# Cross-attention block with an MLP on one core: the squares of two early pieces spread over the middle of the attention stage

## The chip, the cores and the metric

One core of a Trainium2 chip runs the whole program. The metric is the device time of one execution in microseconds (us). Three executions of the kernel before took 258.02, 258.16 and 257.67 us, so the median is 258.02 us.

## What is computed

`x` has 128 sequences of 64 rows with 128 features, and so has the context. In short (all norms over the 128 features):

```python
def prob(x):
    x = tanh(x) * 0.499 + 0.5
    return clip(x / (sum(x) + 1e-8), 1e-8)
q = layernorm(x); v = ctx
qp, kp = prob(q), prob(v)
sid = einsum('bnd,bmd->bnm', qp - kp, log(qp) - log(kp))
attn = softmax(-sid / D ** 0.5)
f = (v - attn @ v) @ W_diff.T + b_diff + q
h = layernorm(f) * ln_g + ln_b
out = layernorm(gelu(h @ W1.T + b1) @ W2.T + b2 + f) * ln_g + ln_b
x = x + out
x = x + (fp8(layernorm(x)) @ fp8(Wf).T + bf)
```

The change is about the layernorm that turns `f` into `h`, for the first eight of the 64 row tiles.

## The kernel before, in words

A tile is 128 rows of 128 features, and there are T = 64 of them. A piece is four tiles (512 columns); the last four tiles are two pieces of two, so `pairs` and `pieces` have NA = NP = 17 members, numbered 0 to 16. All five engines run their own instruction streams, written out by hand with semaphores, in three stages:

- **Stage one** (to about 64 us) loads, takes tanh and the sums, and forms `v @ W_diff.T` (PV) and the first part of F.
- **Stage two** is `phase2`, steps 0 to 18, of which each engine's code has its own version. `at(0)`, `at(1)` and `at(2)` are the pieces that a step handles at three depths. In step n, with piece n: DVE (VectorE) forms diff (L852) and the log ratio (L860), and PE (TensorE) turns both (L1097, L1103). With piece n-1: ACT (ScalarE) copies the two turned blocks out of PSUM (L612 "dT", L614 "lT") and PE multiplies them (L1085, "S"). With piece n-2: ACT takes Exp (L597, E), PE multiplies with PV (L1070, "ep"), and DVE takes a reciprocal (L874) and updates F (L880). ACT also does Ln of piece n (L587) and `kparts` of piece n+1 (L577). POOL (GpSimd) takes one tile in four of the diff and log-ratio work.
- **Stage three** is `phase3`, one step per piece: the MLP (L1043 to L1045 and L1052 on PE, Gelu L563 on ACT), the second layernorm, the residual and the fp8 matmul.

F is complete for a piece once L880 has passed over it, and `f_half` counts half pieces. For stage three a piece needs the variance of F (F has mean zero by construction), so `squares` (L565) runs four ACTIVATE Square with an accumulated sum, each followed by an ACTIVATION_READ_ACCUMULATOR, both recorded as L568. The variance becomes a factor RSTDF either by POOL (`norm_power`, L476 add and L478 power, two pieces at a time) or, for the first EARLY = 2 pieces, by ACT with Ln (L623) and Exp (L626). Then DVE's `take_h` (L838) writes h, PE's `turn_h` (L1033) transposes it into PSUM, ACT's `upper_half` (L557) and DVE's `lower_half` (L843) split it into two parts, and PE's `mlp1` (L1043 to L1045) starts on it.

Where this stands for pieces 0 and 1, in the kernel before: ACT does the four squares, Ln and Exp of piece 0 at the end of step 15 and those of piece 1 at the end of step 16 (L619 to L627). DVE does `take_h(pieces[0])` in step 16 behind the log ratio (L864) and `lower_half(pieces[0])` at the start of the `at(2)` part of step 17 (L868). PE turns h of piece 0 at the start of step 17 (L1060), multiplies with it at the end of step 17 (`mlp1(pieces[0], 0)` and `1`, L1088) and in step 18. ACT loads Gelu's table in step 18 behind the last Exp (L600). POOL's first work of stage three, the accumulating DMA that adds b2 to F of piece 0 (`add_b2`, L410), waits for that h, and behind it stands the quantisation of Wf (L426 to L438).

## Time and profile before

| | |
|---|---|
| median of three executions | 258.02 us (257.67 to 258.16) |
| the profiled execution, its own time | 258.79 us |
| its span | 256.9 us |
| PE busy | 208.1 us (81%) |
| DVE busy | 222.6 us (87%) |
| ACT busy | 217.6 us (85%) |
| POOL busy | 190.3 us (74%) |
| granted TensorE clock, mean | 0.937 |

The span runs from the first to the last instruction of the profiled execution; the 1.9 us between it and 258.79 lie around it. A busy share is an average over stages with different limits, so what an edit is worth has to be read at its place: here the last steps of stage two and the first of stage three, between 116 and 134 us. In the rows below a number in brackets such as [0.30 <-PE bank L1103] is the idle time of the engine just before the instruction, and what ended it.

### The profile page before, as it was taken

To read this page: it belongs to the slowest core of one execution; us is meant where nothing else is said; L and a number is where in the kernel's file an instruction comes from. 1 tells how busy PE (TensorE), PEld (TensorE's weight loads), DVE (VectorE), ACT (ScalarE), POOL (GpSimd) and SP (SyncE) were. 2 spreads that over 40 slices of the span, in tenths; PEclk is the share of its full clock that TensorE was granted. 3 is DMA by queue.
4 is the path that set the end of the run, shared out by engine and by line. 5 is a ranking of instruction groups with operands and counts; after the bars stand their busy time and mean duration, and the time that the engine had idled before them with its cause. 6 is when DMAs were issued, how large, how long until landed. Compare 5 with 4: busy or idle time off the path is not lost.

```text
span 256.9 us, 5935 instructions
## 1 busy us (share of the span) xinstructions
PE 208.1 (81%) x1727; PEld 177.8 (69%) x1727; DVE 222.6 (87%) x835; ACT 217.6 (85%) x782; POOL 190.3 (74%) x253
## 2 busy tenths in 40 slices
PE   2678695655399888986899999999999999998621
PEld 1656584434287666665699999889999999888610
DVE  1999999998879999999633889999999999999983
ACT  4499999998889999988997889988888777876672
POOL 2477656765799999992878496969869698666773
PEclk9997889997569999999999999999999999999955
DMA  5677554540000000000307388698878999987614
GB/s 130 193 218 197 163 153 134 158 125 0 3 0 3 0 3 3 1 3 4 41 0 88 37 106 104 112 149 130 125 124 124 144 113 133 136 130 113 100 41 124
DMA packets 50816, 23.52 MB, mean 92 GB/s; under 512 B 9312, under 2 KB 50656, under 8 KB 50784
## 3 DMA queue, kind: packets, MB, share of 16 engines
q0 software_dynamic: 15856, 7.87, 27.5%
q1 hardware_dynamic: 34496, 15.08, 21.7%
q10 hardware_dynamic: 432, 0.20, 0.4%
q8 instruction: 14, 0.23, 0.4%
q14 instruction: 18, 0.15, 0.2%
HBM read 9.37 MB, written 4.19 MB: 53 GB/s over the span
## 4 chain that ended last, share of the span: by engine, by line
POOL 27%; DVE 24%; ACT 21%; issue 13%; PE 10%; DMA 3%; SPq 0%; POOLq 0%; DVEq 0%; ACTq 0%
POOL F L410 8%; ACT TQK L525 6%; POOL xrstd L452 6%; ACT TQK L541 6%; DVE LN_c L860 5%; POOL orstd L445 5%; DVE q_c L852 5%; POOL F L466 5%; DVE F L880 5%; PE bank L1052 3%; DMA LN_c<-in_ctx_dram 3%; ACT PV L536 3%; ACT vT_c L530 3%; DVE F L905 1%; POOL HALFK L478 1%
## 5 line engine op out<-in xcount | busy, mean ns | idle before, releaser
L1052 PEld LDWEIGHTS bank<-W2T,TQK 128*128 128x128 f32 x512 | 62.9, 191 | 4.6 <-ACT TQK L563 1.2
L1052 PE MATMUL bank<-W2T,TQK 128*128 128x128 f32 x512 | 64.5, 277 | 1.1 <-ACT TQK L563 1.1
L563 ACT ACTIVATE TQK<-bank,b1c 128x512 f32<-128x512 f32 (+1 forms) x68 | 42.9, 664 | 4.6 <-PE bank L1045 4.1
L452 POOL TENSOR_TENSOR xrstd<-xvar,pow_c 128x4 f32<-128x4 f32 (+1 forms) x17 | 18.2, 1072 | 20.4 <-DVE xvar L768 20.4
L365 POOL TENSOR_TENSOR xrstd<-xvar,pow_c 128x4 f32<-128x4 f32 x16 | 16.8, 1052 | 21.2 <-DVE xvar L768 21.2
L1043 PE MATMUL bank<-hTh,W1h 128*128 128x512 f32 (+1 forms) x68 | 30.0, 442 | 0.8 <-DVE hTl L843 0.8
L410 POOL DMA_DIRECT2D F<-rows x17 | 26.0, 1529 | 5.2 <-DVE E_c L838 5.2
L1044 PE MATMUL bank<-hTl,W1h 128*128 128x512 f32 (+1 forms) x68 | 26.0, 382 | 0.0
L1045 PE MATMUL bank<-hTh,W1l 128*128 128x512 f32 (+1 forms) x68 | 25.9, 381 | 0.0
L1001 PE MATMUL bank<-WdT,vT_c 128*128 128x128 f32 x128 | 21.8, 324 | 4.1 <-ACT vT_c L530 3.7
L1001 PEld LDWEIGHTS bank<-WdT,vT_c 128*128 128x128 f32 x128 | 19.3, 231 | 6.5 <-ACT vT_c L530 6.5
L992 PE MATMUL bank<-ident,LN_c 128*128 128x128 f32 x64 | 12.6, 330 | 13.5 <-DMA LN_c<-in_ctx_dram 13.4
L371 POOL TENSOR_TENSOR X<-X,rows 128x512 f32<-128x512 f32 x16 | 20.3, 1269 | 2.0 <-DVE F L822 2.0
L525 ACT ACTIVATE TQK<-LN_c 128x128 f32<-128x128 f32 x64 | 19.2, 325 | 2.4 <-DMA LN_c<-in_ctx_dram 2.4
L992 PEld LDWEIGHTS bank<-ident,LN_c 128*128 128x128 f32 x64 | 8.6, 166 | 17.5 <-DMA LN_c<-in_ctx_dram 17.3
L466 POOL DMA_DIRECT2D F<-rows x14 | 18.6, 1326 | 2.8 <-issue 2.8
L648 ACT ACTIVATE TQK<-F 128x128 f32<-128x128 f32 x64 | 19.0, 314 | 1.2 <-DVE F L900 1.2
L681 ACT ACTIVATE LN_c<-LN_c 128x512 bf16<-128x512 fp8e4 x13 | 8.2, 631 | 13.8 <-DVE LN_c L925 13.8
L1070 PE MATMUL bank<-PV,E_c 64*64 64x129 f32 x256 | 18.4, 282 | 1.6 <-ACT E_c L597 1.6
L860 DVE SCALAR_TENSOR_TENSOR LN_c<-LN_c,LRATIO 128x128 f32<-128x128 f32 x49 | 19.7, 453 | 0.0
L541 ACT ACTIVATE TQK<-F 128x128 f32<-128x128 f32 x64 | 19.3, 330 | 0.2 <-DVE F L822 0.2
L568 ACT ACTIVATE TQK<-F 128x128 f32<-128x128 f32 x64 | 19.0, 312 | 0.0
(131 smaller groups left out, 655.9 us busy)
## 6 DMA issues: line engine op xcount, KB each, us to landing
F<-rows POOLq DMA_DIRECT2D x29, 256.0 KB, 4.7
LN_c<-in_ctx_dram SPq DMA_DIRECT2D x16, 256.0 KB, 3.0
X<-in_x_dram SPq DMA_DIRECT2D x16, 256.0 KB, 3.3
out_dram<-F SPq DMA_DIRECT2D x15, 256.0 KB, 2.4
LN_c<-in_L_xattn_W_dram SPq DMA_DIRECT2D x1, 256.0 KB, 3.9
lT_c<-in_L_xattn_W_dram SPq DMA_DIRECT2D x1, 256.0 KB, 3.7
F<-rows POOLq DMA_DIRECT2D x2, 128.0 KB, 4.8
out_dram<-F SPq DMA_DIRECT2D x2, 128.0 KB, 1.8
```

Source lines behind the costliest of these rows:

```text
L410: pool.dma_start(tiles(chunk(F, k)), over_tiles(b2_r, k.g), accum_op=ALU.add).then_inc(b2_added[k.n % 3], 16)
L452: pool.tensor_tensor(buf(xrstd, x1, G), buf(xvar, x1, G), pow_c[:, 0:x1.g], ALU.pow).then_inc(x1_rstd, 1)
L466: pool.dma_start(tiles(chunk(F, x1)), over_tiles(bf_r, x1.g), accum_op=ALU.add).then_inc(bf_added[x1.n % 3], 16)
L525: last = act.activation(all_tile(TK, k, i), tile(ctx_c, k, i), ACT.Tanh, accum_out=per_tile(SUMK, k, i))
L541: last = act.activation(all_tile(TQ, k, i), all_tile(F, k, i), ACT.Tanh, accum_out=per_tile(SUMQ, k, i))
L563: act.activation(hid(m, j), m1_bank(m, j), ACT.Gelu, bias=b1c[:, j:j + 1]).then_inc(gelu_ready, 1)
L860: last = dve.scalar_tensor_tensor(out=ln_tile(1, k, i), in0=ln_tile(0, k, i), scalar=per_tile(LRATIO, k, i), in1=ln_tile(1, k, i), op0=ALU ...
L1001: last = pe.matmul(P_B[k.n % 3][:, i * D:(i + 1) * D], tile(vT_c, k, i), WdT[:, :], start=(i == 0), stop=False, skip_group_check=True)
L1043: pe.matmul(ps, w_hi, buf(hTh, m), start=True, stop=False)
L1044: pe.matmul(ps, w_hi, buf(hTl, m), start=False, stop=False)
L1045: pe.matmul(ps, w_lo, buf(hTh, m), start=False, stop=True).then_inc(m1_ps, 1)
L1052: last = pe.matmul(M2_B[m.buf][:, i * D:(i + 1) * D], hid(m, j)[:, i * D:(i + 1) * D], W2T[:, j * D:(j + 1) * D], start=(j == 0 and i == 0 ...
```

## The change

`squares` of pieces 0 and 1 is taken apart. In the steps whose `at(1)` is piece 6 to 13 (steps 7 to 14) ACT does the square of one tile, between the copies dT and lT; the last of each four counts `fvar_ready`. In step 15 ACT does one Ln over the eight variances and two Exp, of four columns each, in place of four squares, Ln and Exp in each of steps 15 and 16. `upper_half(pieces[0])` moves from step 17 to the end of step 16. On DVE `take_h(pieces[0])` moves from step 16 to step 15, with a wait for POOL's part of the diff of piece 14 added, and `lower_half(pieces[0])` moves from ahead of the F update of step 17 to behind that of step 16. On PE `turn_h(pieces[0])` moves from the start of step 17 to the start of step 16. Pieces 2 to 16, the second h and stage three keep their code.

```diff
--- before.py
+++ after.py
@@ -89,6 +89,7 @@
     out_d = out.rearrange("b s d -> (b s) d").rearrange("(t p) d -> p t d", p=P)
 
     EARLY = 2
+    SQUARES_AT = 6
     NORMS = NC - 2
     BF_HERE = NP - 3
     XQ_HERE = NP - 4
@@ -562,11 +563,14 @@
                     wait(act, m2_ps, m.n - 1)
                 act.activation(hid(m, j), m1_bank(m, j), ACT.Gelu, bias=b1c[:, j:j + 1]).then_inc(gelu_ready, 1)
 
+            def square(k, i):
+                return act.activation(all_tile(TK, k, i), all_tile(F, k, i), ACT.Square,
+                                      scale=float(D) ** -0.5, accum_out=per_tile(VARF, k, i))
+
             def squares(k):
                 act.wait_ge(f_half, (k.at + k.g) // 2)
                 for i in range(k.g):
-                    last = act.activation(all_tile(TK, k, i), all_tile(F, k, i), ACT.Square,
-                                          scale=float(D) ** -0.5, accum_out=per_tile(VARF, k, i))
+                    last = square(k, i)
                 last.then_inc(fvar_ready, 1)
 
             def kparts(k):
@@ -610,22 +614,27 @@
                     wait(act, s_ps, k.n - 1)
                     act.wait_ge(dT_ps, k.n + 1)
                     act.activation(buf(dT_c, k), D_B[:, 0:k.g * D], ACT.Copy).then_inc(dT_sb, 1)
+                    nth = k.n - SQUARES_AT
+                    if 0 <= nth < EARLY * G:
+                        first = pieces[nth // G]
+                        act.wait_ge(f_half, (first.at + first.g) // 2)
+                        last = square(first, nth % G)
+                        if nth % G == G - 1:
+                            last.then_inc(fvar_ready, 1)
                     act.wait_ge(lT_ps, k.n + 1)
                     act.activation(buf(lT_c, k), L_B[:, 0:k.g * D], ACT.Copy).then_inc(lT_sb, 1)
                 k = at(-1)
                 if k.live:
                     kparts(k)
-                k = at(0)
-                if k.n >= NA - 2 and k.live:
-                    first = pieces[k.n - (NA - 2)]
-                    squares(first)
-                    act.wait_ge(fvar_ready, first.n + 1)
-                    act.activation(of_tiles(VARF, first), of_tiles(VARF, first), ACT.Ln,
+                if is_piece(at(1), SQUARES_AT + EARLY * G):
+                    act.wait_ge(fvar_ready, EARLY)
+                    act.activation(VARF[:, 0:EARLY * G], VARF[:, 0:EARLY * G], ACT.Ln,
                                    bias=eps_c[:, 0:1]).then_inc(fln_ready, 1)
-                    act.wait_ge(fln_ready, first.n + 1)
-                    act.activation(of_tiles(RSTDF, first), of_tiles(VARF, first), ACT.Exp,
-                                   scale=-0.5).then_inc(frstd, 1)
-                if is_piece(at(2), NA - 2):
+                    act.wait_ge(fln_ready, 1)
+                    for first in pieces[0:EARLY]:
+                        act.activation(of_tiles(RSTDF, first), of_tiles(VARF, first), ACT.Exp,
+                                       scale=-0.5).then_inc(frstd, 1)
+                if is_piece(at(2), NA - 3):
                     upper_half(pieces[0])
 
             act.wait_ge(w_done, 1)
@@ -861,12 +870,11 @@
                                                         scalar=per_tile(LRATIO, k, i), in1=ln_tile(1, k, i),
                                                         op0=ALU.add, op1=ALU.subtract)
                     last.then_inc(lr_ready, 1)
-                if is_piece(k, NA - 1):
+                if is_piece(k, NA - 2):
                     dve.wait_ge(frstd, 1)
+                    dve.wait_ge(diff_pool, NC - 1)
                     take_h(pieces[0])
                 k = at(2)
-                if is_piece(k, NA - 2):
-                    lower_half(pieces[0])
                 if k.live:
                     dve.wait_ge(ep_ps, k.n + 1)
                     for i in range(0, k.g, 2):
@@ -882,6 +890,8 @@
                                                         in1=all_tile(F, k, i), op0=ALU.mult, op1=ALU.add)
                         if i % 2 == 1:
                             last.then_inc(f_half, 1)
+                if is_piece(k, NA - 3):
+                    lower_half(pieces[0])
                 if is_piece(k, NA - 2):
                     dve.wait_ge(frstd, 2)
                     dve.wait_ge(dT_ps, NA - 1)
@@ -1057,7 +1067,7 @@
 
             def phase2(at):
                 k = at(2)
-                if is_piece(k, NA - 2):
+                if is_piece(k, NA - 3):
                     turn_h(pieces[0])
                 if k.live:
                     pe.wait_ge(e_ready, k.n + 1)
```

ACT from the Exp of step 14 to the Ln of step 15, before and in the change. The lines are shifted: the square is L568 before and L567 in the change, dT is L612 and L616, lT is L614 and L625.

```order
L597 ACTIVATE E_c<-bank 128x256
L612 ACTIVATE vT_c<-bank 128x512
L614 ACTIVATE lT_c<-bank 128x512
L577 ACTIVATE q_c<-TQK,SHIFT,GAINK 128x128
L587 ACTIVATE LN_c<-TQK,half_c 128x2x256
```

```order
L601 ACTIVATE E_c<-bank 128x256
L616 ACTIVATE vT_c<-bank 128x512
L567 ACTIVATE TQK,NRATIO<-F 128x128
L625 ACTIVATE lT_c<-bank 128x512
L581 ACTIVATE q_c<-TQK,SHIFT,GAINK 128x128
L591 ACTIVATE LN_c<-TQK,half_c 128x2x256
```

A square of one tile, TQK,NRATIO<-F, now stands between the two copies; this step is the last of the eight that have one.

ACT behind kparts of step 15, up to the Exp of step 17 and, in the change, to the table load of step 18, before and in the change.

```order
L568 ACTIVATE TQK,NRATIO<-F 128x128 x4
L623 ACTIVATE NRATIO<-NRATIO,eps_c 128x4
L626 ACTIVATE HALFK<-NRATIO 128x4
L587 ACTIVATE LN_c<-TQK,half_c 128x2x256
L597 ACTIVATE E_c<-bank 128x256
L612 ACTIVATE vT_c<-bank 128x256
L614 ACTIVATE lT_c<-bank 128x256
L568 ACTIVATE TQK,NRATIO<-F 128x128 x4
L623 ACTIVATE NRATIO<-NRATIO,eps_c 128x4
L626 ACTIVATE HALFK<-NRATIO 128x4
L597 ACTIVATE E_c<-bank 128x128
```

```order
L631 ACTIVATE NRATIO<-NRATIO,eps_c 128x8
L635 ACTIVATE HALFK<-NRATIO 128x4 x2
L591 ACTIVATE LN_c<-TQK,half_c 128x2x256
L601 ACTIVATE E_c<-bank 128x256
L616 ACTIVATE vT_c<-bank 128x256
L625 ACTIVATE lT_c<-bank 128x256
L558 ACTIVATE hTh<-bank 128x512
L601 ACTIVATE E_c<-bank 128x128
L616 ACTIVATE vT_c<-bank 128x256
L625 ACTIVATE lT_c<-bank 128x256
L601 ACTIVATE E_c<-bank 128x128
L604 ACT_TABLE_LOAD
```

The two groups x4 are gone, one Ln of 128x8 and the two Exp stand behind kparts of step 15, and the upper half of h (hTh) stands ahead of the Exp of step 17.

DVE from the diff of step 15 on (h of piece 0 is E_c<-F,HALFK, hTl its lower half), before and in the change.

```order
L852 SCALAR_TENSOR_TENSOR q_c<-TQK,GAINQ,q_c 128x128 x2
L860 SCALAR_TENSOR_TENSOR LN_c<-LN_c,LRATIO 128x128 x2
L874 RECIPROCAL nrden<-bank 128x2 x2
L880 SCALAR_TENSOR_TENSOR F<-bank,nrden,F 128x128 x4
L852 SCALAR_TENSOR_TENSOR q_c<-TQK,GAINQ,q_c 128x128 x2
L860 SCALAR_TENSOR_TENSOR LN_c<-LN_c,LRATIO 128x128 x2
L838 TENSOR_TENSOR E_c<-F,HALFK 128x512
L874 RECIPROCAL nrden<-bank 128x2 x2
L880 SCALAR_TENSOR_TENSOR F<-bank,nrden,F 128x128 x4
L843 TENSOR_TENSOR hTl<-bank,hTh 128x512
```

```order
L861 SCALAR_TENSOR_TENSOR q_c<-TQK,GAINQ,q_c 128x128 x2
L869 SCALAR_TENSOR_TENSOR LN_c<-LN_c,LRATIO 128x128 x2
L847 TENSOR_TENSOR E_c<-F,HALFK 128x512
L882 RECIPROCAL nrden<-bank 128x2 x2
L888 SCALAR_TENSOR_TENSOR F<-bank,nrden,F 128x128 x4
L861 SCALAR_TENSOR_TENSOR q_c<-TQK,GAINQ,q_c 128x128 x2
L869 SCALAR_TENSOR_TENSOR LN_c<-LN_c,LRATIO 128x128 x2
L882 RECIPROCAL nrden<-bank 128x2 x2
L888 SCALAR_TENSOR_TENSOR F<-bank,nrden,F 128x128 x4
L852 TENSOR_TENSOR hTl<-bank,hTh 128x512
```

h of piece 0 now stands ahead of the reciprocals and the F update of step 15, and the lower half ahead of the reciprocal of step 17. On PE the four transposes of h (bank<-ident,E_c) move from behind the transposes of step 16 to ahead of the ep matmuls of that step, past ep, S and both groups of transposes.

## Rows read from the trace of the kernel before

**Rows 1.** Busy time by stretch: us, then each engine, granted clock, DMA share, GB/s

```profile
64.00:75.00 11.00, 6.59 (x50) 5.46 (x52) 8.41 (x29) 9.25 (x18) 8.88 (x18) 0.53 0.01 1
...
128.00:200.00 72.00, 72.00 (x519) 65.67 (x518) 59.30 (x195) 63.80 (x241) 58.06 (x62) 1.00 0.71 99
```

**Rows 2.** Timeline, a middle step: start us, us, instruction, [idle before <-releaser]

```profile
106.09 0.59 ACT L612 ACTIVATE vT_c<-bank 128x512 f32<-128x512 f32 x1
106.98 0.60 ACT L614 ACTIVATE lT_c<-bank 128x512 f32<-128x512 f32 x1 [0.30 <-PE bank L1103]
...
106.29 0.66 PE L1103 MATMUL bank<-ident,LN_c 128*128 128x128 f32 x4 [0.51 <-DVE LN_c L860]
```

**Rows 3.** Timeline of ACT, steps 15 to 18

```profile
118.24 0.30 ACT L568 ACTIVATE TQK<-F 128x128 f32<-128x128 f32 x1
118.44 0.19 ACT L568 ACTIVATION_READ_ACCUMULATOR TQK<-F 128x1 f32 x1
118.53 0.29 ACT L568 ACTIVATE TQK<-F 128x128 f32<-128x128 f32 x1
...
119.54 0.30 ACT L623 ACTIVATE NRATIO<-NRATIO,eps_c 128x4 f32<-128x4 f32 x1
119.86 0.21 ACT L626 ACTIVATE HALFK<-NRATIO 128x4 f32<-128x4 f32 x1
119.98 0.71 ACT L587 ACTIVATE LN_c<-TQK,half_c 128x512 f32<-128x512 f32 x1
120.59 0.36 ACT L597 ACTIVATE E_c<-bank 128x256 f32<-128x256 f32 x1
...
123.55 0.39 ACT L614 ACTIVATE lT_c<-bank 128x256 f32<-128x256 f32 x1
...
124.53 0.28 ACT L597 ACTIVATE E_c<-bank 128x128 f32<-128x128 f32 x1
124.83 1.28 ACT L600 ACT_TABLE_LOAD   x1
126.27 1.38 ACT L563 ACTIVATE TQK<-bank,b1c 128x512 f32<-128x512 f32 x2 [0.16 <-PE bank L1045]
```

**Rows 4.** Timeline of DVE, steps 15 to 18 and the first of stage three

```profile
118.36 0.61 DVE L860 SCALAR_TENSOR_TENSOR LN_c<-LN_c,LRATIO 128x128 f32<-128x128 f32 x2
118.88 0.23 DVE L874 RECIPROCAL nrden<-bank 128x2 f32<-128x2 f32 x2
119.15 1.13 DVE L880 SCALAR_TENSOR_TENSOR F<-bank,nrden,F 128x128 f32<-128x128 f32 x4
120.19 0.60 DVE L852 SCALAR_TENSOR_TENSOR q_c<-TQK,GAINQ,q_c 128x128 f32<-128x128 f32 x2
...
124.46 0.69 DVE L843 TENSOR_TENSOR hTl<-bank,hTh 128x512 fp32r<-128x512 f32 x1 [0.90 <-ACT hTh L557]
...
133.34 0.69 DVE L838 TENSOR_TENSOR E_c<-F,HALFK 128x512 f32<-128x512 f32 x1 [3.14 <-POOL HALFK L478]
133.95 0.68 DVE L900 TENSOR_TENSOR F<-bank,F 128x512 f32<-128x512 f32 x1
```

**Rows 5.** Timeline of PE, steps 16 and 17

```profile
121.00 1.10 PE L1070 MATMUL bank<-PV,E_c 64*64 64x129 f32 x16 [1.45 <-ACT E_c L597]
...
122.70 0.38 PE L1103 MATMUL bank<-ident,LN_c 128*128 128x128 f32 x2
...
124.04 0.45 PE L1085 MATMUL bank<-vT_c,lT_c 128*64 128x64 f32 x8
125.29 0.47 PE L1043 MATMUL bank<-hTh,W1h 128*128 128x512 f32 x1 [0.81 <-DVE hTl L843]
```

**Rows 6.** Timeline of POOL, the first DMA that adds b2

```profile
122.55 1.51 POOL L410 DMA_DIRECT2D F<-rows  x1 [5.18 <-DVE E_c L838]
```

**Rows 7.** Two lines of DVE: count, duration ns min/median/max, first and last start

```profile
L860 DVE SCALAR_TENSOR_TENSOR LN_c<-LN_c,LRATIO x49: 337/453/609, 67.3 to 121.0; 128x128 f32<-128x128 f32 x49
...
L905 DVE SCALAR_TENSOR_TENSOR F<-F,orstd,rows x64: 336/343/347, 140.7 to 247.2; 128x128 f32<-128x128 f32 x64
```

## The prediction

> **What bounds the kernel now.** I read the busy time by stretch first, then the timelines of ACT, DVE and PE around the handover from stage two to stage three.
>
> From 128 us on PE is busy for all 72 us of a stretch of 72, at a granted clock of 1.00 [rows 1]. So stage three has no hole of PE's that an earlier piece could fill, but its whole course hangs on when it starts. In a middle step of stage two DVE sets the pace: PE waits 0.51 us for DVE's log ratio before it turns it, and ACT waits 0.30 us for PE before it can copy lT, right behind dT [rows 2]. That 0.30 us is where the change puts a square.
>
> At the handover it is ACT that is late. In step 15 it starts piece 0's squares at 118.24 and reaches its next Ln at 119.98; PE then waits 1.45 us for the Exp of piece 14 [rows 3, 5]. A second group like it stands in step 16. The Exp of piece 16 comes at 124.53, Gelu's table loads from 124.83 for 1.28 us, and the first Gelu starts at 126.27, 0.16 us after PE's release counts [rows 3]. PE meanwhile starts the MLP at 125.29, having waited 0.81 us for the lower half of h [rows 5], which DVE started at 124.46 after 0.90 us idle for ACT's upper half [rows 4].
>
> **The squares in steps 7 to 14.** Eight ACTIVATE Square with their reads come in. In a group they start 0.29 us apart (118.24, 118.53) [rows 3]. The slot between dT and lT is idle for 0.30 us [rows 2]. So lT starts when it did, and I cost this at 0. The cover is thin: a square is an ACTIVATE of 0.30 us with a read of 0.19 us behind it, started 0.20 us after it [rows 3], so the low bound is 0 and the high bound, both lengths end to end, is 0.49 - 0.30 = 0.19 us a step, 1.5 us over eight steps, if ACT never catches up. I take 0, by the row of the same operation in a group, where the instruction behind a read starts 0.09 us after the read does. That `f_half` adds a wait costs nothing: pieces 0 and 1 were done steps earlier. No table load comes in: the printed order has none between the squares and their neighbours.
>
> **ACT at the handover.** What goes from step 15: 119.98 - 118.24 = 1.74 us, and as much from step 16, some 3.5 us. What comes back: one Ln (0.32 us from start to start, 119.54 to 119.86), two Exp (0.12 each, 119.86 to 119.98): 0.56 us. ACT alone is relieved of 2.9 us. Ln over eight columns instead of four I take at the same length. Now Ln starts at 118.24, the first Exp at 118.56 and ends (0.21 long) at 118.77; Ln of piece 16 starts at 118.80 instead of 119.98, the Exp of piece 14 at 118.80 + 0.61 = 119.41 instead of 120.59.
>
> **DVE, which becomes the bound.** `take_h` wants DVE at 118.88, where the reciprocals stood [rows 4], and the factor is there at 118.77: it fits by 0.11 us. The added wait, for POOL's tile of piece 14's diff, is over by then: PE had turned that piece before ACT copied it, ahead of 118.24. From there DVE has no hole. From start to start in [rows 4]: h takes 0.61 (133.34 to 133.95), the reciprocals 0.27 (118.88 to 119.15), the F update 1.04 (119.15 to 120.19), the log ratio of two tiles 0.52 (118.36 to 118.88), and the diff of two tiles, as long (0.60 beside 0.61), the same. So:
> - h of piece 0 from 118.88 to 119.57 (0.69 long); reciprocals of piece 13 at 119.49; F at 119.76; diff of piece 16 at 120.80; its log ratio at 121.32, done (0.61 long) at 121.93;
> - reciprocals of piece 14 at 121.84, F at 122.11, lower half of h at 123.15, done (0.69 long) at 123.84.
>
> PE turns h of piece 0 from 119.6 (it was idle till 121.00), ep of piece 14 follows at about 120.2 and ends 1.10 later, 0.5 us before DVE asks for it. PE's MLP starts 0.14 us after the lower half is done (124.46 + 0.69 = 125.15 to 125.29), so at 123.98 instead of 125.29: **1.31 us sooner**.
>
> **The other branch**, through the last Exp: PE turns piece 16's log ratio at about 122.00, done 0.38 later (122.70 before, as long); lT 0.39; 0.10 until S, which is 0.45 long (123.55 + 0.39 = 123.94 to 124.04); Exp 0.04 after S; table 0.30 after Exp's start, 1.28 long [rows 3, 5]. That is 122.38 + 0.03 + 0.39 + 0.10 + 0.45 + 0.04 + 0.30 + 1.28 = 124.97 instead of 126.11. The first Gelu needs PE as well: 126.27 - 125.29 = 0.98 after 123.98, that is 124.96. So the first Gelu comes 0.03 us after the later of the two, at about 124.99, **1.28 us sooner**. DVE's next late thing, h of piece 2, waits for POOL's power, which waits for the squares of piece 3 in that same chain of ACT [rows 4], and moves with it.
>
> **The sum.** 0 for steps 7 to 14, -1.28 for the handover, passed on in full because every chain of stage three starts from it and PE has no slack there. The profiled execution took 258.79 us, so 257.5; the median of the runs shown is 0.77 us lower, and 258.02 - 1.28 = **256.75 us**. The 2.9 us that ACT loses are not the gain: DVE's 5.0 us without a hole, from 118.88 to 123.84, take their place.
>
> **A rule against it.** POOL's first b2 DMA waits for h of piece 0 and ran at 122.55 for 1.51 us [rows 6]. It moves to about 120.2, beside DVE's diff and log ratio of piece 16, which read two SBUF operands, as L905 does too. L860 took between 337 and 609 ns, while L905, which runs in stage three beside such DMA issues, took 336 to 347 [rows 7]. I therefore add nothing for it. The Trainium skill, "SBUF — State Buffer", section "Who interferes with whom", says that a DVE instruction with two SBUF inputs contends with a GpSimd instruction that reads SBUF. If issuing that DMA counted as such a read, the sum would be that of rival 1 below and not mine; no row here shows it for a DMA.
>
> **Rivals.**
> 1. *DVE's chain is slower than its rows.* The four instructions of diff and log ratio of piece 16 take 0.61 instead of 0.34 us each [rows 7], because POOL now works beside them: 4 x 0.27 = 1.1 us of the 1.28 goes, 257.8 us. For it: L860's spread [rows 7]. Against: L905. The same time comes out if the factor of piece 0 is late, since DVE, the pacing engine, waits for it in step 15 with only 0.11 us to spare.
> 2. *Stage three takes the gain back*: a chain of its own there (POOL's powers, DVE) sets the end whatever PE's start. 258.0 us. For it: POOL and DVE are busy 58 and 59 of 72 us [rows 1]. Against: their first inputs come from the same ACT chain.
> 3. *The squares overfill the slot* (slower). Place: between dT and lT, eight times. If a square holds ACT for 0.49 us, ACT falls back 1.5 us by step 14 and `take_h` stalls DVE by nearly all of it: 258.02 - 1.28 + 1.5 = 258.2 to 258.3 us. It decides against the change from 0.30 + 1.28 / 8 = 0.46 us a square on, and by over 0.2% from about 0.53 us. Against: 0.29 us in a group.
> 4. *The granted clock falls at the handover* (slower). From 64 to 75 us it was 0.53 [rows 1]; 10 us at half clock in stage three, where PE never rests, would cost about 5 us: 261.8 us. Against: PE idles less at 119 to 121 us after the change, and the 1.45 us there did not lower it before.
> 5. *The change does not do what it says*: excluded by the printed order.
>
> **How the numbers follow.** A difference of 0.2% (0.5 us) is about what a measurement of this kernel can tell from none. Forecast 0.72; rival 1 0.11 (within 0.2% in most of it); rival 2 0.08; rival 3 0.06, half of it within 0.2%; rival 4 0.03. Faster by over 0.2%: 0.72 plus the milder part of rival 1 and 3, 0.79. Within 0.2%: 0.15. Slower by over 0.2%: 0.06. The range goes from 256.2 (0.55 below the forecast: 0.3 for starts that close up better than added here, 0.25 for the spread of medians) to 258.0, which takes in rivals 1 and 2.
>
> **What would show it.** In the changed profile: the idle before lT in steps 7 to 14 gone or nearly so, and the pace of the steps unchanged; no wait of DVE ahead of `take_h` in step 15; PE's 1.45 us wait for the Exp of piece 14 gone; the first MLP matmul 1.3 us earlier counted from the start of step 15; the table load 1.1 us earlier; PE fully busy from there on. Wrong, if steps 7 to 14 get longer, if `take_h` waits for ACT, if diff or log ratio of piece 16 take 0.6 us a tile, or if the 1.3 us at the first MLP matmul are smaller at the last one.

## The result, and the profile after

| | before | change |
|---|---|---|
| median, us | 258.54 (257.50 to 259.49, 20 executions) | 257.64 (256.42 to 258.42, 20 executions) |
| ratio to before | | 0.9958, 95% interval 0.9946 to 0.9971 |
| profiled execution, us | 258.79, span 256.9 | 257.25, span 255.4 |

The change is faster by 0.4%. As the ratio gives it, that is 1.1 us (0.75 to 1.4); the forecast was 1.28 us, and the range for the time, 256.2 to 258.0, holds the 257.64. The median of before came out 0.5 us higher over 20 executions than over the three known at the time, so that 258.54 - 1.28 = 257.26 is what the forecast says against the same before. The time of 257.64 lies 0.9 us above the forecast of 256.75: 0.5 us of that is the base, 0.4 us a gain that came out smaller by the medians (0.90 instead of 1.28).

The timeline of ACT in the middle step, to be held against [rows 2], and in steps 15 to 18, against [rows 3]:

```profile
106.12 0.59 ACT L616 ACTIVATE vT_c<-bank 128x512 f32<-128x512 f32 x1
106.60 0.31 ACT L567 ACTIVATE TQK<-F 128x128 f32<-128x128 f32 x1
106.80 0.20 ACT L567 ACTIVATION_READ_ACCUMULATOR TQK<-F 128x1 f32 x1
106.99 0.60 ACT L625 ACTIVATE lT_c<-bank 128x512 f32<-128x512 f32 x1
...
117.31 0.60 ACT L625 ACTIVATE lT_c<-bank 128x512 f32<-128x512 f32 x1 [0.43 <-PE bank L1113]
117.80 0.48 ACT L581 ACTIVATE q_c<-TQK,SHIFT,GAINK 128x128 f32<-128x128 f32 x1
118.18 0.29 ACT L631 ACTIVATE NRATIO<-NRATIO,eps_c 128x8 f32<-128x8 f32 x1
118.50 0.30 ACT L635 ACTIVATE HALFK<-NRATIO 128x4 f32<-128x4 f32 x2
...
121.69 0.28 ACT L601 ACTIVATE E_c<-bank 128x128 f32<-128x128 f32 x1 [0.83 <-PE bank L1095]
...
123.38 0.28 ACT L601 ACTIVATE E_c<-bank 128x128 f32<-128x128 f32 x1 [0.60 <-PE bank L1095]
123.67 1.28 ACT L604 ACT_TABLE_LOAD   x1
124.97 1.31 ACT L564 ACTIVATE TQK<-bank,b1c 128x512 f32<-128x512 f32 x2
```

The square fills the 0.30 us that was idle ahead of lT, and lT starts 0.87 us after dT; in [rows 2] it was 0.89. Behind kparts the two groups of squares are gone, and ACT now waits for PE twice (0.83 and 0.60 us) where before it did not wait for it at all: it is no longer the late one.

The timeline of DVE in the same steps and at the first late power of stage three, against [rows 4]:

```profile
118.83 0.68 DVE L847 TENSOR_TENSOR E_c<-F,HALFK 128x512 f32<-128x512 f32 x1
...
120.74 0.61 DVE L861 SCALAR_TENSOR_TENSOR q_c<-TQK,GAINQ,q_c 128x128 f32<-128x128 f32 x2
121.26 0.61 DVE L869 SCALAR_TENSOR_TENSOR LN_c<-LN_c,LRATIO 128x128 f32<-128x128 f32 x2
...
123.09 0.68 DVE L852 TENSOR_TENSOR hTl<-bank,hTh 128x512 fp32r<-128x512 f32 x1
...
131.96 0.69 DVE L847 TENSOR_TENSOR E_c<-F,HALFK 128x512 f32<-128x512 f32 x1 [3.14 <-POOL HALFK L479]
```

No row from the start of step 15 at 117.78 to the end of the lower half at 123.77 has idle time ahead of it, those left out here included. The four instructions of diff and log ratio from 120.74 took 0.61 us for two tiles, as they did before. POOL's DMA issue stands right across the start of them, and PE starts the MLP 0.83 us behind the start of the lower half, as in [rows 4, 5]:

```profile
120.13 1.51 POOL L411 DMA_DIRECT2D F<-rows  x1 [3.25 <-DVE E_c L847]
```

```profile
119.57 0.66 PE L1043 MATMUL bank<-ident,E_c 128*128 128x128 f32 x4
...
123.92 0.47 PE L1053 MATMUL bank<-hTh,W1h 128*128 128x512 f32 x1 [0.59 <-DVE hTl L852]
...
238.30 0.37 PE L1053 MATMUL bank<-hTh,W1h 128*128 128x256 f32 x1
```

The last of these rows is the last group of MLP-1 matmuls of the kernel. Two rows of before were not among those above, ACT's copy lT of piece 14 and that last group:

```profile
117.36 0.60 ACT L614 ACTIVATE lT_c<-bank 128x512 f32<-128x512 f32 x1 [0.51 <-PE bank L1103]
```

```profile
239.56 0.36 PE L1043 MATMUL bank<-hTh,W1h 128*128 128x256 f32 x1
```

From the copy on, the first MLP matmul comes 6.61 us later instead of 7.93, the first Gelu 7.66 instead of 8.91, the last MLP-1 group 120.99 instead of 122.20: **1.32, 1.25 and 1.21 us sooner**. Between 128 and 200 us PE is still busy throughout [rows 1]:

```profile
128.00:200.00 72.00, 72.00 (x519) 65.64 (x518) 60.17 (x197) 63.76 (x244) 56.64 (x58) 1.00 0.74 102
```

### The profile page after: what moved, and what is told of

Read it like the earlier page. It is cut to its first block, busy times and chain, and to the rows that moved or that the text cites. A ratio compares the mean times of both kernels' runs of the same rounds, so it can differ in the third digit from the quotient of the medians.

```text
span 255.4 us, 5935 instructions
## 1 busy us (share of the span) xinstructions
PE 205.9 (81%) x1727; PEld 174.9 (68%) x1727; DVE 222.1 (87%) x835; ACT 216.7 (85%) x781; POOL 190.1 (74%) x253
## 4 chain that ended last, share of the span: by engine, by line
POOL 27%; DVE 27%; ACT 19%; issue 13%; PE 10%; DMA 3%; SPq 0%; DVEq 0%; POOLq 0%; ACTq 0%
POOL F L411 8%; POOL xrstd L453 6%; ACT TQK L526 6%; ACT TQK L542 6%; DVE F L888 6%; DVE q_c L861 6%; DVE LN_c L869 6%; POOL orstd L446 5%; POOL F L467 5%; PE bank L1062 3%; ACT PV L537 3%; ACT vT_c L531 3%; DMA LN_c<-in_ctx_dram 3%; DVE F L915 1%; POOL HALFK L479 1%
## 5 line engine op out<-in xcount | busy, mean ns | idle before, releaser
L564 ACT ACTIVATE TQK<-bank,b1c 128x512 f32<-128x512 f32 (+1 forms) x68 | 42.7, 663 | 4.4 <-PE bank L1055 4.2
L453 POOL TENSOR_TENSOR xrstd<-xvar,pow_c 128x4 f32<-128x4 f32 (+1 forms) x17 | 18.6, 1092 | 20.5 <-DVE xvar L777 20.5
L1002 PE MATMUL bank<-ident,LN_c 128*128 128x128 f32 x64 | 11.5, 308 | 15.7 <-DMA LN_c<-in_ctx_dram 15.7
L1011 PE MATMUL bank<-WdT,vT_c 128*128 128x128 f32 x128 | 19.1, 294 | 4.3 <-ACT vT_c L531 3.9
L1011 PEld LDWEIGHTS bank<-WdT,vT_c 128*128 128x128 f32 x128 | 16.4, 200 | 7.4 <-ACT vT_c L531 7.4
L1002 PEld LDWEIGHTS bank<-ident,LN_c 128*128 128x128 f32 x64 | 7.8, 155 | 19.8 <-DMA LN_c<-in_ctx_dram 19.7
L542 ACT ACTIVATE TQK<-F 128x128 f32<-128x128 f32 x64 | 19.6, 346 | 0.8 <-DVE F L831 0.8
L657 ACT ACTIVATE TQK<-F 128x128 f32<-128x128 f32 x64 | 19.0, 314 | 1.2 <-DVE F L910 1.2
L861 DVE SCALAR_TENSOR_TENSOR q_c<-TQK,GAINQ,q_c 128x128 f32<-128x128 f32 x49 | 17.8, 413 | 2.0 <-POOL q_c L384 2.0
L567 ACT ACTIVATE TQK<-F 128x128 f32<-128x128 f32 x64 | 19.3, 316 | 0.0
```

The source lines that it names most:

```text
L453: pool.tensor_tensor(buf(xrstd, x1, G), buf(xvar, x1, G), pow_c[:, 0:x1.g], ALU.pow).then_inc(x1_rstd, 1)
L542: last = act.activation(all_tile(TQ, k, i), all_tile(F, k, i), ACT.Tanh, accum_out=per_tile(SUMQ, k, i))
L564: act.activation(hid(m, j), m1_bank(m, j), ACT.Gelu, bias=b1c[:, j:j + 1]).then_inc(gelu_ready, 1)
L861: last = dve.scalar_tensor_tensor(out=tile(diff_c, k, i), in0=all_tile(TQ, k, i), scalar=per_tile(GAINQ, k, i), in1=tile(diff_c, k, i), op ...
L1011: last = pe.matmul(P_B[k.n % 3][:, i * D:(i + 1) * D], tile(vT_c, k, i), WdT[:, :], start=(i == 0), stop=False, skip_group_check=True)
```

## The experiments

All times of this table but the first two columns are from one profiled execution each, in us from the start of ACT's copy lT of piece 14: first MLP-1 matmul, first Gelu, last group of MLP-1 matmuls, end of the span. The last column, in us above the change, is explained behind the table.

| run | median | ratio to before, 95% | MLP | Gelu | last MLP-1 | end | against the change at equal clock |
|---|---|---|---|---|---|---|---|
| before | 258.54 | | 7.93 | 8.91 | 122.20 | 139.58 | +1.42 ± 0.20 |
| e8_before_again | 258.32 (one) | | 7.93 | 8.91 | 122.31 | 139.57 | |
| change | 257.64 | 0.9946 to 0.9971 | 6.61 | 7.66 | 120.99 | 138.14 | 0 |
| e0_change | 257.35 | 0.9912 to 0.9951 | 6.61 | 7.66 | 121.06 | 138.15 | |
| e10_change_third | 257.37 | 0.9922 to 0.9972 | 6.53 | 7.58 | 120.92 | 138.06 | |
| e1_squares_only | 257.85 | 0.9917 to 0.9968 | 6.78 | 7.88 | 121.35 | 138.05 | +0.44 ± 0.32 |
| e2_grouped | 257.72 | 0.9919 to 0.9965 | 6.61 | 7.66 | 120.98 | 138.16 | +0.05 ± 0.43 |
| e3_two_a_step | 257.84 | 0.9933 to 0.9965 | 6.53 | 7.58 | 120.88 | 138.07 | +0.47 ± 0.35 |
| e4_dve_twice | 256.92 | 0.9908 to 0.9952 | 7.21 | 8.26 | 121.46 | 138.41 | -0.09 ± 0.43 |
| e5_act_filler | 257.67 | 0.9926 to 0.9967 | 6.61 | 7.66 | 121.13 | 138.16 | +0.17 ± 0.43 |
| e6_pool_h | 256.56 | 0.9891 to 0.9945 | 6.44 | 7.42 | 120.74 | 137.79 | -0.15 ± 0.43 |
| e7_lower_first | 257.08 | 0.9900 to 0.9955 | 5.96 | 7.66 | 120.65 | 137.85 | -0.18 ± 0.43 |
| e9_all_early | 257.36 | 0.9926 to 0.9957 | 5.94 | 7.65 | 120.26 | 137.45 | |
| e11_all_early | 256.97 | 0.9894 to 0.9951 | 5.87 | 7.57 | 120.23 | 137.41 | -0.59 ± 0.31 (with e9) |

**Equal clock.** Each execution lists its mean granted clock, from 0.916 to 0.960, and within one kernel the time goes with it: of e6's six executions the three at 0.959 and 0.960 took 255.96 to 256.21 us, the two at 0.934 took 257.71 and 257.84. A straight line with one slope for all, through the 163 executions of these runs that have a clock, gives 0.44 us (standard error 0.04) for each 0.01 of the clock. The last column is what is left between kernels once that is taken out, with a 95% bound. The bound treats all executions as one sample, though they come from several batches on different chips. Batch by batch, at equal clock, the change is 1.80 ± 0.40 us faster than before in that of e0 and 1.40 ± 0.37 in that of e10. The 20 executions of before in the result list no clock, so for that batch there is no such figure; without the 20 of the change the pooled one is 1.52 ± 0.28. Each ratio in the table is to executions of before in the same batch, whose medians were 259.14 us (e0 to e3), 259.01 (e4 to e7), 258.84 (e9) and 258.99 (e10, e11).

### The change and before, repeated

> The change itself once more, beside the kernel before on the same chip, as the yardstick for the three kernels run with it. By the trace of the changed kernel the handover gives 1.3 us (first Gelu 126.27 to 124.97), so the time should be 1.0 to 1.4 us below before. If the 0.9 us between the two medians is the whole effect and 0.4 us is lost elsewhere, it should be 0.7 to 1.0 us below.

> The kernel before, for a second trace of it. Theory (the code up to step 15 is the same in all kernels, and what differs from run to run lies ahead of step 15): from the start of step 15 on DVE it should repeat the first trace within 0.1 us: table load at 7.0, first MLP matmul at 7.45, first Gelu at 8.4, end at 139.1, while the start of step 15 itself may lie anywhere from 116.7 to 118.5. If the tail differs by more than 0.3 us, the end cannot be compared between single traces either.

Measured: 257.35 us and 258.32. The medians' difference to before was 1.8 us in this batch, above both of the ranges expected for e0 (1.0 to 1.4 and 0.7 to 1.0), and 0.9 in the one of the result. In the profiled executions the part from lT of piece 14 on repeated within 0.01 us at Gelu and at the end, for the change and for before, while step 15 itself (DVE's first diff of piece 15) began at 117.78 and 117.45 in the change, at 117.83 and 117.38 before. At the last MLP-1 group the repeats lie within 0.11 us. So between these pairs of traces the difference lies almost wholly ahead of step 15, where the kernels do the same work but for the squares.

### Only the squares

> The squares in steps 7 to 14, the one Ln and the two Exp stay; h of piece 0, its transpose, upper and lower half go back to the steps they had before. Theory (ACT's squares were the delay): DVE's log ratio of piece 16 is ready at 121.33 without h ahead of it, PE then turns h between it and ep of piece 15, the last Exp comes at 123.6, the table load at 123.9 and the first Gelu at about 125.2 instead of 126.27: 1.05 us below before, only 0.2 to 0.3 us above the change. Rival (the earlier h carries the gain): at most 0.3 us below before, 1 us above the change.

```diff
-                if is_piece(at(2), NA - 3):
+                if is_piece(at(2), NA - 2):
                     upper_half(pieces[0])
...
-                if is_piece(k, NA - 2):
+                if is_piece(k, NA - 1):
                     dve.wait_ge(frstd, 1)
-                    dve.wait_ge(diff_pool, NC - 1)
                     take_h(pieces[0])
```

lower_half and turn_h also go back to their places of before. The timeline of ACT, steps 16 and 17:

```profile
120.63 0.28 ACT L601 ACTIVATE E_c<-bank 128x128 f32<-128x128 f32 x1 [1.04 <-PE bank L1094]
...
121.97 0.60 ACT L558 ACTIVATE hTh<-bank 128x512 fp32r<-128x512 f32 x1 [0.27 <-PE bank L1042]
122.96 0.28 ACT L601 ACTIVATE E_c<-bank 128x128 f32<-128x128 f32 x1 [0.38 <-PE bank L1094]
```

Gelu comes 1.04 us sooner than before, as expected (1.05); the other 0.22 us is the move of h, whose transposes here stand ahead of ep and S of step 17, so that the upper half (0.27 us of idle time) and the last Exp (0.38 us) come late. At the last MLP-1 group the move is worth 0.36 us, and at equal clock 0.44 ± 0.32. At the end of the span the profiled e1 is none the slower (138.05), mostly for a reason of the tail that the last section shows.

### The squares in groups, and twice as many

> As the change, but the squares stand as two groups of four, in the steps whose middle piece is 6 and 10, between the copies dT and lT. Theory (ACT has slack towards DVE and only has to catch up): a group of 1.2 us overfills the 0.4 us slot by 0.8 us, PE's own 0.4 to 0.5 us wait and the 0.3 us ahead of S take it in, two steps later it is made up: within 0.2 us of the change. Rival (one tile a step is what makes it free): each group delays the steps by about 0.8 us, 1.6 us above the change.

> As the change, with a second square of the same tile in each of the eight slots (its output and sum go where nothing reads them). Each step is overfilled by about 0.2 us (0.29 us more in a slot with 0.1 us left), 1.5 us by step 14. Theory A (the lateness stays with ACT until DVE waits for the factor of piece 0, and the idle time of step 15, 0.37 + 0.43 us and the empty slot, takes up about 1 us of it): 0.3 to 0.7 us above the change. Theory B (every step pays, as my rival 3 priced it): 1.5 us above the change. If ACT had more room than the rows show: 0.

```diff
-                        last = square(first, nth % G)
-                        if nth % G == G - 1:
-                            last.then_inc(fvar_ready, 1)
+                    if k.n in (SQUARES_AT, SQUARES_AT + G):
+                        squares(pieces[(k.n - SQUARES_AT) // G])
```

```diff
                         act.wait_ge(f_half, (first.at + first.g) // 2)
+                        act.activation(all_tile(TK, pieces[2 + nth // G], nth % G), all_tile(F, first, nth % G),
+                                       ACT.Square, scale=float(D) ** -0.5, accum_out=sso[:, nth:nth + 1])
                         last = square(first, nth % G)
```

The added squares of e3 write tiles that nothing reads. e2 equals the change in every column of the trace within 0.02 us: a whole group in the slot, 0.87 us too long for it, costs nothing that can be seen from lT of piece 14 on, once the steps behind it have given ACT time again (by the time, 0.05 ± 0.43 us). In e3 the two squares take 0.58 us in a slot of 0.30, eight times:

```profile
90.09 0.31 ACT L621 ACTIVATE TQK<-F 128x128 f32<-128x128 f32 x1
90.29 0.20 ACT L621 ACTIVATION_READ_ACCUMULATOR TQK<-F 128x1 f32 x1
90.38 0.30 ACT L567 ACTIVATE TQK<-F 128x128 f32<-128x128 f32 x1
...
90.67 0.59 ACT L627 ACTIVATE lT_c<-bank 128x512 f32<-128x512 f32 x1
```

The pace of steps 5 to 14 stayed 3.436 us (change: 3.437), and the lateness of ACT, 0.6 us against DVE by step 15, came out as one wait at take_h:

```profile
120.00 0.69 DVE L849 TENSOR_TENSOR E_c<-F,HALFK 128x512 f32<-128x512 f32 x1 [0.43 <-ACT HALFK L637]
```

Counted from DVE's start of step 15 the end is 0.54 us later than in the change, and 0.47 ± 0.35 at equal clock. Counted from ACT's lT, as in the table, it is not later at all: ACT itself stood later. So eight extra squares cost 0.5 us, as theory A had it (0.3 to 0.7), not the 8 x 0.28 = 2.2 us by which they overfill their slots.

### Which engine bounds the handover now

> As the change, but DVE multiplies F of piece 0 by its factor twice in step 15 (the first result goes to the second half of hTl, which nothing reads before it is written anew): 0.6 us more on DVE. Theory (DVE runs without a hole from there to the lower half and bounds both branches): first MLP matmul and first Gelu 0.6 us later than in the change, and the end 0.6 us later. Rival (PE or ACT bounds the handover, DVE has room): 0 to 0.2 us.

> As the change, with two extra squares (of piece 4, results unused) on ACT in step 16 behind the upper half of h of piece 0, 0.6 us more where ACT is idle for 0.83 us. Theory (ACT no longer bounds the handover): first Gelu within 0.1 us of the change, end the same. Rival (what is left on ACT still bounds it, and each square removed there gave its own length): 0.6 us later.

```diff
                     dve.wait_ge(diff_pool, NC - 1)
+                    dve.tensor_tensor(tiles(hTl[:, C:2 * C]), tiles(chunk(F, pieces[0])),
+                                      over_features(of_tiles(RSTDF, pieces[0]), G), ALU.mult)
                     take_h(pieces[0])
```

```diff
                     upper_half(pieces[0])
+                    for i in range(2):
+                        act.activation(all_tile(TK, pieces[4], i), all_tile(F, pieces[4], i), ACT.Square,
+                                       scale=float(D) ** -0.5, accum_out=sso[:, i:i + 1])
```

Neither addition is used by anything. The timelines of DVE in e4 and of ACT in e5:

```profile
118.25 0.68 DVE L876 TENSOR_TENSOR hTl<-F,HALFK 128x512 fp32r<-128x512 f32 x1
118.85 0.68 DVE L847 TENSOR_TENSOR E_c<-F,HALFK 128x512 f32<-128x512 f32 x1
```

```profile
120.86 0.60 ACT L558 ACTIVATE hTh<-bank 128x512 fp32r<-128x512 f32 x1
121.35 0.30 ACT L640 ACTIVATE TQK<-F 128x128 f32<-128x128 f32 x1
...
121.64 0.30 ACT L640 ACTIVATE TQK<-F 128x128 f32<-128x128 f32 x1
...
122.28 0.28 ACT L601 ACTIVATE E_c<-bank 128x128 f32<-128x128 f32 x1 [0.25 <-PE bank L1098]
```

The multiply holds DVE for 0.60 us, and MLP and Gelu come 0.60 us later each; at the last MLP-1 group 0.47 is left, at the end 0.27, where 0.6 was expected. The two squares take 0.58 us out of ACT's wait of 0.83 and neither MLP nor Gelu moves. DVE bounds the handover, and at that place ACT has at least these 0.58 us to spare. In the time of e4 the half microsecond cannot be seen (-0.09 ± 0.43 at equal clock, against +0.27 by the trace); the verdict rests on the trace.

### POOL forms h, and the lower half ahead of the reciprocals

> Squares as in the change. POOL, idle from 117 to 120 us, forms h of piece 0 in place of DVE; PE turns it at the start of step 17 and does S of piece 16 ahead of ep of piece 15. Theory (DVE's 0.6 us for h stood ahead of the last log ratio): its log ratio of piece 16 is done 0.6 us sooner than in the change; then the upper half of h becomes the last thing: lower half from 122.9, MLP at 123.8 instead of 123.92, first Gelu at 124.75 instead of 124.97: 0.2 us sooner than the change. Rival (POOL's work slows DVE's diff and log ratio, or POOL takes longer than 1.3 us): no gain or up to 0.4 us later.

> As the change, but DVE's lower half of h of piece 0 stands ahead of the reciprocals of piece 14 instead of behind its F update: the MLP's first matmul should come 0.5 to 0.6 us sooner (5.6 instead of 6.14 us after the start of step 15), while the last Exp and the table load stay, so the first Gelu stays at 7.2. It tells which of the two carries stage three. If ACT's chain does (the squares of piece 3 and POOL's power behind them): the end stays. If PE's start does: the end comes 0.3 to 0.6 us sooner.

e6 is e1's order with `take_h` of piece 0 as a POOL instruction, and S of piece 16 ahead of ep of piece 15. e7 is the change with one move:

```diff
                 k = at(2)
+                if is_piece(k, NA - 3):
+                    lower_half(pieces[0])
                 if k.live:
...
-                if is_piece(k, NA - 3):
-                    lower_half(pieces[0])
```

In e6 Gelu comes 0.24 us sooner than in the change from ACT's copy, 0.15 later from DVE's start of step 15, since the order of the two differs; its interval overlaps that of the change, and its low median goes with its clock (0.950 on average, the change 0.939). It stays inconclusive.

In e7, timelines of DVE and PE, PE's start no longer waits for DVE:

```profile
122.08 0.68 DVE L852 TENSOR_TENSOR hTl<-bank,hTh 128x512 fp32r<-128x512 f32 x1
```

```profile
123.17 0.45 PE L1095 MATMUL bank<-vT_c,lT_c 128*64 128x64 f32 x8
123.56 0.50 PE L1053 MATMUL bank<-hTh,W1h 128*128 128x512 f32 x1
```

MLP starts 0.66 us sooner, Gelu does not move (the branch through the last Exp and the table load holds it), and 0.3 us is left at the last MLP-1 group and at the end. Where the rest is lost is seen below, beside e9.

### All four pieces' squares early: a better version

> As e7_lower_first, and the squares of pieces 0 to 3 all stand in stage two, as groups of four in the steps whose middle piece is 5, 7, 9 and 11; none are left between the first Gelus. Theory (with PE's start earlier by 0.66 us, e7 gained only 0.3 us since h of piece 2 still waited for POOL's power behind the squares of piece 3): POOL's first power comes right behind the quantisation of Wf, 2 us sooner than in the change, the rest of stage three follows PE's start, and the end comes 0.6 us sooner than in the change, 0.3 us sooner than in e7. Rival (stage three is carried by ACT's chain from the table load, which stays): no sooner than e7. Against both: four groups two steps apart overfill ACT in stage two, and the table load comes later by up to 1 us.

> The change for the third time, beside e11 on the same chip. From the start of step 15 to the end the profiled execution takes 137.67 us, as in the two before (within 0.02). Over all timed executions so far the time falls by 0.42 us (standard error 0.05) for each 0.01 that the mean granted clock of an execution is higher, and at equal clock the change lies 1.4 us below before. If the scatter of the difference of medians (0.9 us in one batch, 1.8 in another) is the clock's doing, the difference at equal clock is again 1.2 to 1.7 us here, whatever the medians give. If it is chip or batch, it leaves that.

> e9 again with more rounds. By the two traces its end lies 0.68 us below the change's, counted from the start of step 15 (136.99 against 137.67). If that is real, its median lies 0.3 to 1.0 us below that of the change of this call at equal clock. If the extra groups of squares in the middle of stage two cost something ahead of step 15 that the count from step 15 cannot see, the difference is 0.2 us or less.

```diff
                     gelu(pieces[0], 1)
-                    squares(pieces[2])
                     upper_half(pieces[1])
                     gelu(pieces[0], 2)
-                    squares(pieces[3])
...
+                    if k.n in (5, 7, 9, 11):
+                        squares(pieces[(k.n - 5) // 2])
```

This stands on top of e7, and the eight single squares of the change are taken out with it. The timeline of POOL in the change, then in e9:

```profile
129.92 0.20 POOL L477 TENSOR_TENSOR NRATIO<-NRATIO,eps_c 128x8 f32<-128x8 f32 x1 [1.71 <-ACT TQK L567]
130.20 1.68 POOL L479 TENSOR_TENSOR HALFK<-NRATIO,pow_c 128x8 f32<-128x8 f32 x1
```

```profile
128.72 0.20 POOL L477 TENSOR_TENSOR NRATIO<-NRATIO,eps_c 128x8 f32<-128x8 f32 x1
129.00 1.68 POOL L479 TENSOR_TENSOR HALFK<-NRATIO,pow_c 128x8 f32<-128x8 f32 x1
```

POOL's wait of 1.71 us for the squares is gone, h of piece 2 comes 1.76 us sooner than in the change, and the end 0.4 us sooner than in e7, 0.7 than in the change.

That is the size that the expectation gave, but most of it came by another road. e9 also frees ACT: eight squares no longer stand between the first Gelus, and the fourth Gelu starts 11.16 us after lT of piece 14 instead of 12.21 (e7) and 12.43 (the change). PE's second matmul of the MLP waits for the Gelus. Its last 24 matmuls for piece 0 and the MLP-1 group behind them, in e7, then in e9:

```profile
128.57 3.13 PE L1062 MATMUL bank<-W2T,TQK 128*128 128x128 f32 x24
131.45 0.48 PE L1053 MATMUL bank<-hTh,W1h 128*128 128x512 f32 x1
```

```profile
128.83 2.84 PE L1055 MATMUL bank<-W2T,TQK 128*128 128x128 f32 x24
131.42 0.47 PE L1046 MATMUL bank<-hTh,W1h 128*128 128x512 f32 x1
```

In e7 these matmuls take 3.13 us, with 0.2 us of idle time inside that ends with ACT's Gelu (L564); in e9, and in before and the change too, they take 2.84. Counted from lT, PE's 0.62 us of lead over the change shrinks here to 0.33 in e7, and stays at 0.63 in e9. So 0.30 of the 0.4 us between e7 and e9 is there at 131.42, before PE turns h of piece 2 (132.90 in e9), and h of piece 2 is, by the code, the first thing on PE's way that POOL's earlier power could bring forward. That h was still wanted sooner: in e7 DVE finishes h of piece 2 15.13 us after lT, later than e9's PE turns it (15.03). No run moved one of the two alone, so how they share the gain behind 131.42 stays open.

At equal clock e9 and e11 together are 0.59 ± 0.31 us faster than the change and 2.0 ± 0.3 faster than before; against e10, in the same batch, e11 is 0.70 ± 0.48 us faster, where 0.3 to 1.0 was expected. In the raw ratios their intervals overlap the change's.

In time e10 did what was expected: 1.40 us faster than before at equal clock (1.2 to 1.7). Its expectation failed in one number: 137.97 us from DVE's start of step 15, not 137.67. From the start of step 5 to that of step 14 a step took 3.41 us there instead of 3.437, step 14 itself 3.31, DVE entered step 15 0.38 us earlier against ACT's copy than in the change, and the slack of take_h was gone:

```profile
117.79 0.69 DVE L847 TENSOR_TENSOR E_c<-F,HALFK 128x512 f32<-128x512 f32 x1 [0.22 <-ACT HALFK L635]
```

From ACT's copy on, e10 is within 0.1 us of the other two.

## Why the prediction was right

**The squares cost 0: right.** The slot's idle time is gone, lT starts as before, and a step of stage two took no longer with the squares (3.41 to 3.456 us in the three executions of the change, 3.456 in both of before). e2 shows that even groups are free as far as can be seen. The bound of 0.49 us a square was too wide: behind a square and its read the next instruction starts 0.29 us after the square (e3: 90.09 to 90.38).

**The handover: right, term by term.** Forecast for the first MLP matmul 1.31 us, measured 1.32; for the first Gelu 1.28, measured 1.25; table load 1.1, measured 1.10. take_h found its factor ready: the first of the two Exp, at 118.50 and 0.2 long as before, was done 0.1 us before take_h started at 118.83, as worked out. h of piece 2, which the forecast had moving with ACT's chain, did so: 14.65 us after lT instead of 15.98. By e1 the squares alone bring 1.04 of the 1.25 us, the move of h the rest. That DVE takes over as the bound is shown by e4 and e5.

**Passed on in full: right in its size.** At the last MLP-1 group 1.27 us is left (means of the two profiled executions of before and the three of the change, from ACT's copy). At the end it is 1.46; the 0.19 us more come from the tail (last section), which the forecast had not in view. At equal clock the times differ by 1.42 ± 0.20 us; the measured ratio, 1.1 us (0.75 to 1.4), takes no account of the clock. The reason given, that PE has no slack in stage three, holds only in part: e7 starts PE 0.66 us earlier still and gives 0.3, since the fourth Gelu then comes too late for PE. A row in which PE is busy 72.00 of 72 us does not exclude that, as e7's says 71.98.

**The time itself: in the range with some luck.** The forecast of 256.75 us stood on a median of three executions that was 0.52 us below that of twenty. The measured 257.64 lies inside 256.2 to 258.0 because the range reached up for rivals 1 and 2, which did not occur.

**The rule, and rival 1: out in its first form.** Diff and log ratio of piece 16 kept 0.61 us for two tiles beside POOL's DMA issue (120.13, 1.51 us long). The Trainium skill, "SBUF — State Buffer", section "Who interferes with whom", has DVE instructions with two SBUF inputs contend with GpSimd's reads, and adds that a probe did not see a `tensor_tensor` stall a DMA, for which it infers the reason. This trace, with another two-input instruction, agrees: POOL's issue took 1.51 us, as in [rows 6]. Rival 1's second form, the factor late at take_h, does occur: 0.22 us in e10. It costs nothing from ACT's copy on, as it comes when DVE is early.

**Rival 2** (stage three takes it back) fell with the 1.27 us. It was half alive for changes other than this one: of e7's 0.66 us at PE's start 0.3 came through, of e4's 0.60 us 0.27.

**Rival 3 was mis-priced.** It charged lateness of ACT in full at the end ("`take_h` stalls DVE by nearly all of it"). e3 overfilled the slots by 2.2 us in all, and the end moved by 0.5.

**Rival 4** (clock) did not come: 1.00 from 110 to 200 us in both. The prediction had allowed 0.25 us for the spread of medians; three batches gave 0.9, 1.8 and 1.6 us for the same two kernels. How much of that spread is the clock's is not shown: with it taken out the last two are 1.8 and 1.4, and for the first it is not on record.

## What to carry to other kernels

A group of work that sits at a handover between stages, on the engine that is late there, can be cut up and put into that engine's short waits further up: here it then cost nothing that could be seen, and even overfilled slots cost little, as long as the engine catches up before somebody waits for it. Predict the gain from the next chain that becomes the bound (here DVE's 5 us without a hole), not from the 2.9 us that leaves the relieved engine. To measure half a per cent, count in the trace from an event just ahead of the change, and compare times at equal granted clock and within one batch. To see where a gain is lost, compare the same group of matmuls in both traces: one that takes longer than its twin hides a wait that the busy share does not show.

## What was not expected of the hardware

**The granted clock ahead of stage three differs from execution to execution.** With the same code the clock is low in other stretches; the windows of before and of its repeat, 5 to 40 and 40 to 76 us (granted clock is the third number from the end):

```profile
5.00:40.00 35.00, 25.21 (x147) 21.39 (x145) 32.19 (x155) 31.48 (x170) 21.73 (x19) 0.90 0.65 187
40.00:76.00 36.00, 21.28 (x148) 16.86 (x148) 31.60 (x135) 33.55 (x138) 25.56 (x34) 0.81 0.23 67
```

```profile
5.00:40.00 35.00, 22.43 (x148) 18.50 (x146) 31.95 (x155) 31.80 (x171) 21.76 (x19) 1.00 0.65 186
40.00:76.00 36.00, 23.59 (x151) 18.92 (x151) 31.97 (x137) 33.54 (x138) 25.84 (x34) 0.72 0.23 67
```

The mean over the execution is 0.937 in both, and yet their times differ by 0.47 us (258.79 and 258.32): the mean clock does not account for all of the scatter.

**Stage two has several paces.** From the start of step 5 to that of step 14 a step took 3.41, 3.437 or 3.456 us in three executions of the change, and 3.456 in both of before; in the other runs it lay between 3.42 and 3.47. What picks one was not tested.

**The tail has three forms.** In the last steps POOL takes a power of two columns (L453), then a product (L459 "nrden"), while DVE's L946, with two SBUF inputs, runs across them. The timelines of POOL in before, in the change and in e1:

```profile
250.03 0.71 POOL L452 TENSOR_TENSOR xrstd<-xvar,pow_c 128x2 f32<-128x2 f32 x1 [0.71 <-DVE xvar L768]
...
250.81 0.75 POOL L458 TENSOR_TENSOR nrden<-xmv,xrstd 128x2 f32<-128x2 f32 x1
```

```profile
248.72 1.09 POOL L453 TENSOR_TENSOR xrstd<-xvar,pow_c 128x2 f32<-128x2 f32 x1 [0.71 <-DVE xvar L777]
...
249.89 0.19 POOL L459 TENSOR_TENSOR nrden<-xmv,xrstd 128x2 f32<-128x2 f32 x1
```

```profile
248.37 0.71 POOL L453 TENSOR_TENSOR xrstd<-xvar,pow_c 128x2 f32<-128x2 f32 x1 [0.71 <-DVE xvar L777]
...
249.16 0.20 POOL L459 TENSOR_TENSOR nrden<-xmv,xrstd 128x2 f32<-128x2 f32 x1
```

In before the product is long, in the change the power, in e1 neither. From the start of the power to POOL's next instruction behind the product it is 1.50, 1.32 and 0.94 us. In the change DVE's L946 started 0.16 us ahead of the power; in before and in e1 the same instruction started 0.19 and 0.21 us behind it. The 0.18 us between before and the change is the part of the end's 1.46 us that the handover did not bring. The 0.38 us between the change and e1 is most of why e1's end hides what the move of h brings: the stretch from the last MLP-1 group to the end was 16.70 us there instead of 17.15. That the two engines collide is inferred from the overlap; no run took one of them away.
